# The last products of tiles 8 and 9 of the first graph layer are made between the second layer's first transposes

**Trace summary.** The page is one execution under the profiler, slowest core; times in us unless marked ns, Lnnn a source line. Parts: engine busy times, 40 slices in busy tenths (PEclk is TensorE's granted clock), DMA queues, the critical chain, the costliest instruction groups (busy, mean ns, idle before and its releaser), DMA issues.

```text
span 2573.5 us, 32332 instructions
## 1 busy us (share of the span) xinstructions
PE 2502.0 (97%) x11778; PEld 1981.4 (77%) x11778; DVE 1229.0 (48%) x2254; ACT 861.9 (33%) x1724; POOL 1350.3 (52%) x1078
## 2 busy tenths in 40 slices
PE   7779999999999999999999999999999999999999
PEld 3348687887888878888788888888888887888877
DVE  7785867233341452374010100345444455777676
ACT  4551320211212123213121111333333335788742
POOL 6888888888777200000777400344344444666467
PEclk9889999999999999999999999999999999999999
DMA  6654532455322351372432222455555555667644
GB/s 217 174 124 58 130 33 34 65 128 128 53 54 64 105 177 47 114 247 83 143 110 85 81 77 81 151 165 164 163 163 164 166 161 160 192 205 225 174 151 138
DMA packets 186527, 331.77 MB, mean 129 GB/s; under 512 B 73080, under 2 KB 73960, under 8 KB 186374
## 3 DMA queue, kind: packets, MB, share of 16 engines
q1 hardware_dynamic: 102038, 236.92, 27.6%
q0 software_dynamic: 84160, 92.80, 18.2%
q10 hardware_dynamic: 176, 0.06, 0.0%
HBM read 241.10 MB, written 88.56 MB: 128 GB/s over the span
## 4 chain that ended last, share of the span: by engine, by line
PE 86%; POOL 7%; issue 3%; DVE 2%; DMA 2%; ACT 0%; SPq 0%; DVEq 0%; POOLq 0%
PE bank L1115 86%; POOL wtab L856 7%; DMA raw<-in_L_gnn_weight 0%; DVE acc L1610 0%; DMA wtab<-wsum,idx 0%; DMA land<-atab 0%; DVE partial L1538 0%; DVE wide L1564 0%; DVE hT_lo L1555 0%; DMA ytab<-stage 0%; DMA msg<-ytab,row_r 0%; ACT hT_hi L961 0%; DMA raw<-wtab 0%; DVE same L1437 0%; ACT wide L969 0%
## 5 line engine op out<-in xcount | busy, mean ns | idle before, releaser
L1115 PE MATMUL bank<-wide,hT_hi 128*128 128x512 f32 (+1 forms) x5440 | 1696.9, 393 | 11.0 <-DVE wide L1564 8.7
L1115 PEld LDWEIGHTS bank<-wide,hT_hi 128*128 128x128 f32 (+1 forms) x5440 | 999.0, 186 | 243.1 <-issue 6.0
L1115 PE MATMUL bank<-wide,hT_lo 128*128 128x512 f32 (+1 forms) x2720 | 1063.2, 391 | 0.0
L891 POOL DMA_INDIRECT msg<-ytab,row_r x352 | 390.4, 1109 | 587.7 <-DVE split L1715 338.3
L1115 PEld LDWEIGHTS bank<-wide,hT_lo 128*128 128x128 f32 (+1 forms) x2720 | 504.4, 185 | 117.7
L1564 DVE TENSOR_TENSOR wide<-raw,wide 128x512 fp32r<-128x512 f32 x272 | 186.5, 705 | 495.8 <-ACT wide L969 495.4
L981 ACT ACTIVATE stage<-bank 128x512 f32<-128x512 f32 (+1 forms) x180 | 107.4, 597 | 664.8 <-PE bank L1115 656.2
L856 POOL DMA_INDIRECT atab<-cnt_a,idx x157 | 267.8, 1706 | 47.9 <-issue 46.9
L1715 DVE SCALAR_TENSOR_TENSOR split<-msg,inv_r,split 128x512 fp32r<-128x512 f32 x352 | 261.4, 749 | 41.6 <-ACT one_hot L1033 33.0
L1698 DVE TENSOR_TENSOR acc<-bank,acc 128x512 f32 x176 | 121.6, 691 | 292.3 <-PE bank L1115 290.2
L856 POOL DMA_INDIRECT wtab<-wsum,idx x132 | 217.1, 1645 | 54.2 <-issue 39.0
(11 more groups left out here) (202 smaller groups left out, 1861.5 us busy)
## 6 DMA issues: line engine op xcount, KB each, us to landing
ytab<-stage SPq DMA_DIRECT2D x144, 256.0 KB, 2.5
raw<-in_L_gnn_weight SPq DMA_DIRECT2D x128, 256.0 KB, 5.2
counts_raw<-atab SPq DMA_DIRECT2D x30, 640.0 KB, 4.2
land<-atab SPq DMA_DIRECT2D x30, 640.0 KB, 6.1
x<-acc SPq DMA_DIRECT2D x27, 512.0 KB, 5.4
atab<-zeros SPq DMA_DIRECT2D x20, 640.0 KB
wtab<-zeros SPq DMA_DIRECT2D x2, 4096.0 KB, 18.2
raw<-wtab SPq DMA_DIRECT2D x32, 256.0 KB, 3.9
```

The lines of the kernel that those rows point to most:

```text
L891: pool.indirect_dma_start(out=msg[:, i % MSG_SLOTS, :], out_offset=None, in_=ytab[half], in_offset=bass.IndirectOffsetOnAxis(ap=row_r[:, t ...
L1115: return nc.tensor.matmul(o, l, r, start=start, stop=stop, **kw)
```

**Timings so far.**

| | value |
|---|---|
| median of 3 runs | 2573.33 us (2572.87 to 2573.92) |
| the profiled execution's own time | 2575.24 us |
| its span | 2573.5 us |
| TensorE busy | 2502.0 us, 97% of the span |
| VectorE busy | 1229.0 us, 48% |
| ScalarE busy | 861.9 us, 33% |
| chain that ended last | TensorE 86%, POOL 7%, VectorE 2%, DMA 2% |
| granted TensorE clock, mean | 0.992 of full speed |

**Reference program.**

```python
h = jnp.maximum(_layernorm(x, axis=-1), 0.0)
# L0: W is a 1024x1024 matrix built from 20000 weighted edges by scatter-add
x = x + (h @ W.T + bias)                      # x: 1250 x 1024, float32
h = jnp.maximum(_layernorm(x, axis=-1), 0.0)
# L1, two layers of this form, on the same edges (agg = segment_sum of h[src])
x = x + L1(h)                                 # h @ W_self + mean @ W_neigh + b
...
```

**Patch.** In the last pass of the edge product, TensorE makes tiles 0 to 7 as before, but leaves tiles 8 and 9 for later: tile 8 is made in place 80 of the second layer, behind transposes 0 to 3 of chunk 0, and tile 9 in place 81, behind transposes 4 and 5. The six fill products ahead of the transposes write bank 0 instead of bank 2, with a wait on either side of them. On VectorE, one half of tiles 4 and 5 is added between the moments and the norm of each of the tiles 0 to 3, tiles 6 and 7 are added behind the last of these norms (before, all of tiles 4 to 7 were added between them), and tile 8 is added in place 80, tile 9 in place 82 ahead of the moments of tile 4. Tile 9's banks are 7 and 6 instead of 5 and 4.

```diff
--- before.py
+++ after.py
@@ -60,7 +60,7 @@
 
 HELD = 3
 HELD_IN = [0, 1, 2, 3, 4, 5]
-LAST_IN = [6, 7, 0, 1, 2, 7, 6, 5, 4, 3, 7, 6, 5, 4]
+LAST_IN = [6, 7, 0, 1, 2, 7, 6, 5, 4, 3, 7, 6, 7, 6]
 EDGE_SEQ = [(i, n, half) for i in range(len(PASSES))
             for n in (list(range(HELD, TILES)) + list(range(HELD)) if i == len(PASSES) - 2 else range(TILES)) for half in range(2)]
 USE_NO = {u: i for i, u in enumerate(EDGE_SEQ)}
@@ -81,6 +81,9 @@
         return LAST_IN[2 * (n - HELD) + half]
     return 3 + USE_NO[i, n, half] % EDGE_BANKS
 
+
+
+LATE = {8: (0, 0), 9: (1, 2)}
 
 
 TAKEN_BEFORE, LAST_USE = {}, {}
@@ -1308,8 +1311,12 @@
                     pe.wait_ge(waits_ready, 1)
                 if (i, n, half) == (len(PASSES) - 1, 0, 0):
                     idle(LAST_FILL, 7)
-                edge_group(i, n, half, PASSES[i])
-            idle(TURN_FILL, 2)
+                if i < len(PASSES) - 1 or n not in LATE:
+                    edge_group(i, n, half, PASSES[i])
+
+            pe.wait_ge(acc_done, ACC_NO["edge", (len(PASSES) - 1, 4, 0)])
+            idle(TURN_FILL, 0)
+            pe.wait_ge(acc_done, ACC_NO["edge", (len(PASSES) - 1, 5, 0)])
             for p in range(PARTS * EDGE_GROUPS, PLACES):
                 group, part = divmod(p, PARTS)
                 if group < GATE_U:
@@ -1318,6 +1325,10 @@
                             sum_counts(SUMS_AT[group], i)
                     for t, c, f in TURN_AT.get(p, ()):
                         turn(t, c, f)
+                    for n, (made, _) in LATE.items():
+                        if p == PARTS * EDGE_GROUPS + made:
+                            for half in range(2):
+                                edge_group(len(PASSES) - 1, n, half, PASSES[-1])
                     if p == PLACES_SUMMED:
                         sum_places()
                     if p - 1 in HOT_AT:
@@ -1791,13 +1802,12 @@
             last = len(PASSES) - 1
             for n in range(H1_ROWS):
                 take_edge(last, n)
-            for n, ahead, behind in ((0, ((4, 0), (4, 1)), ()), (1, ((5, 0), (5, 1)), ((6, 0),)), (2, ((6, 1), (7, 0)), ()), (3, ((7, 1),), ())):
+            for n, tile, half in ((0, 4, 0), (1, 4, 1), (2, 5, 0), (3, 5, 1)):
                 take_moments(1, n)
-                for tile, half in ahead:
-                    take_edge(last, tile, (half,))
+                take_edge(last, tile, (half,))
                 take_norm(1, n)
-                for tile, half in behind:
-                    take_edge(last, tile, (half,))
+            for tile in (6, 7):
+                take_edge(last, tile)
 
             for p in range(PARTS * EDGE_GROUPS, PLACES):
                 group, part = divmod(p, PARTS)
@@ -1818,8 +1828,9 @@
                     for t, c, f in TURN_AT.get(p, ()):
                         turn_lo(t, c, f)
 
-                    for tile, half in {PARTS * EDGE_GROUPS: ((8, 0), (8, 1), (9, 0)), PARTS * EDGE_GROUPS + 1: ((9, 1),)}.get(p, ()):
-                        take_edge(last, tile, (half,))
+                    for n, (_, at) in LATE.items():
+                        if p == PARTS * EDGE_GROUPS + at:
+                            take_edge(last, n)
                     if part == PARTS - 1 and group in SUMS_AT:
                         after_sums(SUMS_AT[group], TILES - 1)
                 if p in NORM_AT:
```

**Outcome.** Run time stayed within half a per cent, up by 0.13%.

The kernel after the change takes 2576.28 us (median of 21 runs, 2572.34 to 2581.13), the kernel before it 2573.36 us (21 runs, 2569.38 to 2576.63). The ratio is 1.0013, with a 95% interval of 1.0007 to 1.0018: about 3.3 us slower, a small loss (1.8 to 4.6 us); the medians lie 2.9 us apart. The forecast was 2575.3 us.

What follows compares the result with a forecast made beforehand. TensorE was taken to set the pace from chunk 1's transposes on; their start, delayed through VectorE's moments of tile 4, moves the time by +2.0 us to 2575.3 us, range 2572.6 to 2578.0 us.

Steps and rivals of the forecast that it cites:

- The first transposes start 2.1 to 2.5 us earlier: Chunk 0's first transposes, at 304.28 before, start near 302, as four of eight additions leave VectorE's stretch before the shift.
- Twelve products move into TensorE's busy stretch: Late products of tiles 8 and 9 cost TensorE 2 x 1.5 us; transposes 6 and 7 come at 311.3, 0.8 us later.
- The moments of tile 4 start 2.0 us later: VectorE, at 313.06 before: splits 0.8 us later plus tile 9's additions, 1.25 us; chunk 1 then starts near 323.6.
- The clock may fall in the new gap: TensorE idle some 4.5 us, 297.7 to 302.2; half speed would add 2 to 3 us; one chance in six.
- From the start of the transposes of tiles 4 to 6 on TensorE sets the pace: From chunk 1's transposes, at 321.60 before, the kernel time moves by what their start moves.
- The sum, +2.0 us, 2575.3 us: Whole kernel: chunk 1's later start gives +2.0 us, 0.08%, without the possible clock loss.
- within 0.2% of the kernel before: Whole kernel time: within 0.2% given 91%, slower by over 0.2% 7%, faster by over 0.2% 2%.
- Faster was bounded by the idle times of 1.39 and 0.53 us: TensorE's waits before the first and chunk 1's transposes bound any gain to 2571.4 us; faster by over 0.2% given 2%.

**Why the prediction was right, and where it was off.**

The main cause of the measured loss (ratio 1.0013, some 3.3 us): the stage from the first moments of the second layer's norm to the transposes of tiles 4 to 6 grew from 30.2 us to 33.6 us (32.5 us in a second profile), and two things made it grow, shown by taking them away. TensorE's clock fell to half in an idle gap of 4.5 us that the change opened: with that gap filled by products that nobody reads, the stage took 31.7 us, 1.9 us less (0.8 us less than in a second profile of the changed kernel, in which the clock was slow for half as long). And VectorE added tile 9 right ahead of the moments of tile 4: with these two additions moved into an idle gap of VectorE as well, the stage took 30.5 us, another 1.2 us less. With both gone the ratio was 1.0008 and 0.9996 in two measurements (mean 1.0002), against 1.0013 and 1.0016 for the changed kernel. The two causes are shown in the stage; in the time they show only when both measurements are pooled, since in the first the median with both edits was only 0.3 us below that of the unchanged copy beside it. What was left of the change then, the late products against the earlier start of the transposes, came to 0.3 us of the stage.

- **The first transposes start 2.1 to 2.5 us earlier, since four of eight additions leave VectorE's chain.** Right. Counted from the first moments they started 12.9 us in before (304.28 - 291.39) and 10.5 us in after (301.42 - 290.88): 2.35 us earlier.
- **Twelve products move into TensorE's busy stretch, 2.9 us, so transposes 6 and 7 come 0.8 us later.** Right in kind. With the clock held up they came at 310.39 - 290.93 = 19.46 us, against 310.49 - 291.39 = 19.10 us before: 0.4 us later. In the changed kernel itself they came at 312.27 - 290.88 = 21.39 us, 2.3 us later; the difference is the clock.
- **The moments of tile 4 start 2.0 us later, behind the later splits and both additions of tile 9, and pass that on to chunk 1.** The mechanism was right: in all eight profiles the transposes of tiles 4 to 6 started 8.53 to 8.55 us after the moments of tile 4. The additions measured 1.28 us, the whole term 1.5 us once the clock was held up (31.67 - 30.21), not 2.0 us. The difference is the step before: the sum took the first transposes as 2.1 us earlier and the twelve products as 2.9 us (it also writes them as 2 x 1.5 us), where 2.4 and 2.7 us were measured with the clock up, so transposes 6 and 7 came 0.4 and not 0.8 us later.
- **The clock may fall in the new gap and cost 2 to 3 us, one chance in six.** This is the step that failed, in its odds and not in its kind. The gap was forecast as 297.7 to 302.2, 4.5 us, and measured 4.46 us. The clock fell in both profiles of the changed kernel, in the one with tile 9 added sooner, and behind a gap of 2.76 us in the kernel before without its filler: four profiles out of four with the gap open, none out of three with it filled. The price was smaller than forecast, 0.8 to 1.9 us. It belonged in the sum. The odds were taken from a sparsely used stretch near 170 us, but the same trace had closer cases: in stretches where TensorE was otherwise busy it waited 2.49 us ahead of 582.31 us and 3.03 us ahead of 2449.47 us, and behind each the clock fell to 0.50 for about 3.4 us.
- **From the start of the transposes of tiles 4 to 6 on TensorE sets the pace, so the time moves by what that start moves.** Only roughly right. Some 260 us later TensorE waits for the fifth tile of counts. What the read of its table waited for last was TensorE in the kernel before, but GpSimd's additions to that table in both profiles of the changed kernel. Counted from the start of the stage, the products behind this wait came 3.1 and 1.5 us later than before in these two profiles, where the stage itself was 3.4 and 2.3 us longer.
- **The sum, +2.0 us, 2575.3 us.** That the forecast came within about 1 us is partly luck. Two errors partly offset each other: the order of VectorE cost 1.5 us instead of 2.0 us, and the clock was left out. With it the sum is 1.5 + (0.8 to 1.9) = 2.3 to 3.4 us. The measured 2576.28 us lies in the range of 2572.6 to 2578.0 us, and within 0.2% of the kernel before, as was given 91%.
- **Faster was bounded by the idle times of 1.39 and 0.53 us.** That held. With the clock kept up and tile 9 added sooner, the wait ahead of chunk 1 was still 0.42 us, for the same chain of norms.

The reason why an earlier start was worth nothing: the transposes of chunk 1 wait for the norms of tiles 4 to 6 on VectorE and ScalarE, and the head of that chain is whatever VectorE does last before the moments of tile 4. The change brought the first transposes forward by 2.35 us and pushed this head back by 3.4 us (315.94 - 290.88 = 25.06 us, against 313.06 - 291.39 = 21.67 us).

What stays open: the timing resolves neither half of the loss by itself. With the gap filled alone the ratio was 1.0008, with tile 9 sooner alone 1.0011, each with an interval 0.0018 wide. Their separate sizes rest on the stage in one or two profiles each. The wait for the fifth tile of counts adds scatter of its own: the read of its table took 9.60 us before, 9.41 us after and 10.03 us with both edits, and whether the clock falls behind it is worth 1.6 us. Whether the stage's loss changes how often that happens is not shown; no run separates the two.

**What to carry to other kernels.**

Work moved out of a wait is not free where it lands: look for the next wait for another engine, and ask what that engine does just ahead of the step that it waits for; 1.3 us of additions there cost 1.2 us of the stage, which they gave back when they stood in an idle gap one place earlier. When a move opens an idle gap of some microseconds in front of TensorE, count the clock as part of the price, look in the trace for what it did behind waits of the same length, and fill the gap with products that end before the real ones can start. Measure a difference of this size by a stage of the trace, counted from its own start, and take two profiles.

**What the runs showed of the hardware.**

The granted clock fell to 0.50 behind idle gaps of 4.46 us (from 300.2 to 307.1 us in one execution, half as long in another) and behind one of 2.76 us that two waits of 0.9 and 1.0 us had preceded. In this last case it fell only in the slice from 303 to 304, when the transposes had already begun at 303.22, and with tile 9 added sooner it fell near 302.6, when they had begun at 302.07. It stayed at 1.00 through gaps of 0.9, 1.0 and 1.4 us in the kernel before, with products between them. A wait alone does not decide it: behind 3.03 us near 2450 us it fell in six profiles of eight, and near 582 us it fell behind 2.36 us in one profile and not behind 2.95 us in another. How long the clock stayed low in the stage, 3.4 to 6.9 us, differed between executions of the same program.
